# Attention softmax: the shift through PSUM, a ratio in place of the normalised probabilities, and the step loop written out

**Profile.** One profiled execution on the slowest core, in us unless ns is written; L12 is line 12 of the kernel. 1 busy time (PEld: TensorE's weight loads), 2 busy tenths in 40 slices (PEclk: granted clock), 3 DMA queues, 4 the chain that ended last, 5 costly groups with the idle time before them and its releaser, 6 DMA issues.

```text
span 495.2 us, 10197 instructions
## 1 busy us (share of the span) xinstructions
PE 453.9 (92%) x2895; PEld 399.5 (81%) x2896; DVE 297.4 (60%) x796; ACT 209.6 (42%) x560; POOL 276.6 (56%) x321
## 2 busy tenths in 40 slices
PE   5987989886899999999999999999999999999990
PEld 4977989874688888888878888888888888888880
DVE  2688998879866466376437644664764376443440
ACT  1143554652255355355325533553553265323320
POOL 7176576321358568667736772686577367723221
PEclk9698998999999999999999999999999999999995
DMA  7801111149148467556515751665575101211210
GB/s 221 322 1 45 58 50 64 64 111 198 34 97 149 86 107 114 118 97 118 118 32 95 116 116 32 101 114 120 99 117 116 32 11 32 32 33 21 32 21 11
DMA packets 81287, 42.75 MB, mean 86 GB/s; under 512 B 60808, under 2 KB 79120, under 8 KB 81008
## 3 DMA queue, kind: packets, MB, share of 16 engines
q1 hardware_dynamic: 73728, 32.64, 30.0%
q0 software_dynamic: 7088, 9.84, 11.5%
q10 hardware_dynamic: 448, 0.01, 0.1%
HBM read 33.30 MB, written 9.18 MB: 86 GB/s over the span
## 4 chain that ended last, share of the span: by engine, by line
PE 70%; DVE 13%; issue 6%; POOL 4%; DMA 3%; ACT 2%; DVEq 1%; SPq 0%; POOLq 0%
PE bank L1050 60%; PE bank L1047 9%; DMA wo_sb<-in_L_conv_Wo_dram 2%; POOL w_lo L392 2%; DVE s_col L829 1%; POOL out_dram L577 1%; DVE st L739 1%; DMA xg<-normed_tokens,gather_idx 1%; DVE s_neg L840 1%; POOL w2T_lo L392 1%; DVE prob L865 1%; ACT p_col L639 1%; DVE prob L861 1%; DVE s_top L839 1%; ACT p_row L641 1%
## 5 line engine op out<-in xcount | busy, mean ns | idle before, releaser
L1050 PE MATMUL bank<-w_hi,xgT_hi 128*128 128x512 f32 x288 | 122.8, 426 | 4.2 <-issue 4.0
L1050 PE MATMUL bank<-w_lo,xgT_hi 128*128 128x512 f32 x288 | 114.1, 396 | 0.0
L1050 PE MATMUL bank<-w_hi,xgT_lo 128*128 128x512 f32 x288 | 113.4, 394 | 0.0
L982 DVE TENSOR_TENSOR hid<-bank,gated 128x256 f32<-128x256 f32 x144 | 60.1, 417 | 79.3 <-ACT gated L699 79.3
L699 ACT ACTIVATE gated<-bank 128x256 f32<-128x256 f32 x144 | 55.4, 385 | 114.3 <-PE bank L1050 114.0
L986 DVE TENSOR_TENSOR hT_lo<-bank,hT_hi 128x256 fp32r<-128x256 f32 x144 | 59.7, 415 | 67.0 <-ACT hT_hi L703 67.0
L577 POOL DMA_INDIRECT out_dram<-y_sb,scatter_idx x36 | 58.0, 1612 | 74.4 <-DVE y_sb L993 56.1
L1050 PE MATMUL bank<-w2T_hi,hT_hi 128*128 128x256 f32 x288 | 87.0, 302 | 0.9 <-DVE hT_lo L986 0.9
L703 ACT ACTIVATE hT_hi<-bank 128x256 fp32r<-128x256 f32 x144 | 54.9, 382 | 75.4 <-PE bank L1047 75.4
L392 POOL TENSOR_TENSOR w_lo<-wT,w_hi 128x512 fp32r<-128x512 f32 x56 | 78.5, 1720 | 10.7 <-ACT w_hi L681 10.7
L1050 PE MATMUL bank<-w2T_lo,hT_hi 128*128 128x256 f32 x288 | 81.0, 281 | 0.0
(11 more groups left out here) (215 smaller groups left out, 732.1 us busy)
## 6 DMA issues: line engine op xcount, KB each, us to landing
raw<-in_L_ffn_w_dram SPq DMA_DIRECT2D x84, 256.0 KB, 5.0
raw<-in_L_ffn_w_dram SPq DMA_DIRECT2D x3, 1024.0 KB, 13.5
out_dram<-x_sb SPq DMA_DIRECT2D x8, 256.0 KB, 2.1
normed_tokens<-xn SPq DMA_DIRECT2D x8, 256.0 KB, 2.2
x_sb<-in_x_dram SPq DMA_DIRECT2D x2, 512.0 KB, 7.0
x_sb<-in_x_dram SPq DMA_DIRECT2D x1, 1024.0 KB, 11.5
xg<-normed_tokens,gather_idx POOLq DMA_INDIRECT x36
out_dram<-y_sb,scatter_idx POOLq DMA_INDIRECT x36, 3.8
```

Of the source, the lines that this page charges most:

```text
L982: nc.vector.tensor_tensor(hid[q % 2][:], UP[q % 2][:, QW:2 * QW], gated[q % 2][:], ALU.mult).then_inc(hid_ready, 1)
L1050: return nc.tensor.matmul(ps, lhsT, rhs, start=start, stop=stop)
```

**Old kernel.**

| what | value |
|---|---|
| median of 3 runs | 496.86 us (495.28 to 496.86) |
| profiled execution, its own time | 497.0 us |
| its span in the profile | 495.2 us |
| attention stage | to about 108 us of the span |
| TensorE busy | 453.9 us (92%) |
| VectorE busy | 297.4 us (60%) |
| ScalarE busy | 209.6 us (42%) |
| GpSimd busy | 276.6 us (56%) |
| a looped step, 64.79 to 74.25 us | 9.46 us |
| VectorE, TensorE, GpSimd, ScalarE busy in it | 8.99, 8.33, 6.55, 4.87 us |

**Computes.**

```python
xn = layernorm(x)
q, k, v = xn @ Wq.T + bq, xn @ Wk.T + bk, xn @ Wv.T + bv
r_attn = softmax(q k over the row    - dist(w) / (2 sigma^2))
c_attn = softmax(q k over the column - dist(h) / (2 sigma^2))
x = x + (r_attn v + c_attn v) @ Wo.T + bo
t = layernorm(x)
x = x + sum over the top 2 experts of weight * w2 (silu(w1 t) * (w3 t))
```

**Change tried.** The shift of the exponent, cq - (maximum + cq), was made by two operations on all four values of a partition, in SBUF. Now the first writes minus the sum into columns of the PSUM bank of the scores, and the second reads it there; each is done per tile, with cq as the scalar of a partition. The probabilities of the column softmax are no longer divided by their sum: those of the row softmax are multiplied by the ratio of the two sums and added to the unnormalised ones, which go on to the transposes, and the output is multiplied by the reciprocal of the column sum where it joins the residual. The loop over steps 4 to 7 is written out.

```diff
+        TOP = [S[:, 2 * m:2 * m + 2] for m in range(M2)]
...
-            with eng.Fori(2, B // 2) as pair:
-                if ch:
-                    ch.start((pair - 2) * (2 * links) + done)
-                step(pair * 2, 0, NOW | LAST | OLD | OLDEST)
-                step(pair * 2 + 1, 1, NOW | LAST | OLD | OLDEST)
...
+            for i in range(4, B):
+                step(i, i % 2, NOW | LAST | OLD | OLDEST)
...
-                    const = cq[:].broadcast_to([P, M2, 2])
-                    ch.link(nc.vector.tensor_tensor(s_top[:], s_max[:], const, ALU.add))
-                    nc.vector.tensor_tensor(s_neg[:], const, s_top[:], ALU.subtract).then_inc(smax_ready, 1)
+                    for m in range(M2):
+                        ins = nc.vector.tensor_scalar(TOP[m], s_max[:, m, :], cq[:, m, :], -1.0, ALU.add, ALU.mult)
+                    ch.link(ins)
+                    for m in range(M2):
+                        ins = nc.vector.tensor_scalar(s_neg[:, m, :], TOP[m], cq[:, m, :], None, ALU.add)
+                    ins.then_inc(smax_ready, 1)
...
-                    view = x_sb[:, rows2(i - 2), :]
-                    nc.vector.tensor_tensor(view, O[:].rearrange("p (t d) -> p t d", t=M2), view, ALU.add).then_inc(x2_ready, 1)
+                    for m in range(M2):
+                        view = x_sb[:, bass.ds((i - 2) * M2 + m, 1), :].rearrange("p t d -> p (t d)")
+                        last = nc.vector.scalar_tensor_tensor(view, O[:, m * D:(m + 1) * D], p_inv[:, m, 1:2], view, ALU.mult, ALU.add)
+                    last.then_inc(x2_ready, 1)
...
                     for m in range(M2):
-                        ins = nc.vector.tensor_scalar(prob[:, m, :], p_col[:, m, :], p_inv[:, m, 1:2], None, ALU.mult)
+                        ins = nc.vector.tensor_scalar(p_ratio[:, m, :], p_inv[:, m, 0:1], p_sum[:, m, 1:2], None, ALU.mult)
                     ch.link(ins)
                     for m in range(M2):
-                        own = prob[:, m, m * P:(m + 1) * P]
-                        ins = nc.vector.scalar_tensor_tensor(own, p_row[:, m, :], p_inv[:, m, 0:1], own, ALU.mult, ALU.add)
+                        own = p_col[:, m, m * P:(m + 1) * P]
+                        ins = nc.vector.scalar_tensor_tensor(own, p_row[:, m, :], p_ratio[:, m, :], own, ALU.mult, ALU.add)
...
-                            ins = transpose(PT[:, c * IMG + m * P:c * IMG + (m + 1) * P], prob[:, m, c * P:(c + 1) * P])
+                            ins = transpose(PT[:, c * IMG + m * P:c * IMG + (m + 1) * P], p_col[:, m, c * P:(c + 1) * P])
```

More of the change, by code:

```diff
@@ L59 @@
 PAIRS = K * TT // PAIR
-DVE_LINKS = 5
-POOL_LINKS = 4
 ALU = mybir.AluOpType
@@ L204, in build @@
         s_max = sb1("s_max", [P, M2, 2])
-        s_top = sb1("s_top", [P, M2, 2])
         s_neg = sb1("s_neg", [P, M2, 2])
@@ L210, in build @@
         p_inv = sb1("p_inv", [P, M2, 2])
-        prob = sb1("prob", [P, M2, IMG])
+        p_ratio = sb1("p_ratio", [P, M2, 1])
         pT_hi = sb1("pT_hi", [P, M2, IMG], F32R)
@@ L326, in build, with phase1 @@
         START = 16
-        def phase1(eng, step, ch=None, links=0):
+        def phase1(eng, step):
             step(0, 0, NOW)
@@ L334, in phase1 @@
             step(3, 1, NOW | LAST | OLD | OLDEST | START)
-            done = ch.n if ch else 0
-            with eng.Fori(2, B // 2) as pair:
-                if ch:
-                    ch.start((pair - 2) * (2 * links) + done)
-                step(pair * 2, 0, NOW | LAST | OLD | OLDEST)
-                step(pair * 2 + 1, 1, NOW | LAST | OLD | OLDEST)
-                assert not ch or ch.n == 2 * links
-            if ch:
-                ch.start(done + (B - 4) * links)
+            for i in range(4, B):
+                step(i, i % 2, NOW | LAST | OLD | OLDEST)
             step(B, 0, LAST | OLD | OLDEST)
@@ L540, in _ @@
             pool.sem_inc(first_rstd, 1)
-            phase1(pool, step, ch, POOL_LINKS)
+            phase1(pool, step)
             pool.wait_ge(gw_ready, 1)
@@ L884, in first_lo @@
                     prep_lo_unit(dve, nc.vector, u, u, 0, FT)
-            phase1(dve, step, ch, DVE_LINKS)
+            phase1(dve, step)
             def over_experts(ap):
```

**Predicted.** VectorE was taken to bound the attention steps. Shift (4.7 less 0.9), normalisation (1.8 less 0.4) and loop (0.5) summed to 5.7 us, of which TensorE may keep 0.4; forecast 491.5 us, range 489.0 to 494.8.

**Outcome.** The edit saved 0.97% of the run time.

The changed kernel takes 491.73 us in the median of 10 runs (489.47 to 493.22), and the kernel before, timed beside it, 496.61 us (494.36 to 497.9). The ratio is 0.9903, with a 95% interval of 0.9882 to 0.9923: about 4.8 us faster. The profiled execution has a span of 489.8 us, where before it was 495.2 us.

The account below looks back on a forecast made before the run.

Parts of the forecast that it names:

- VectorE sets the pace, and what the steps save reaches the end: Attention stage: VectorE busy 8.7 to 9.0 of 9.2 to 9.5 us a step; later parts unchanged, so savings reach the end.
- The size of the shift: Shift in the eight attention steps: four long steps give 4.7 us, four short operations cost 0.9 us.
- The mechanism: Shift's additions: two-input SBUF operations wait for something shared with GpSimd; forms reading or writing PSUM should escape it.
- The ratio: 0.4 us less work: Normalisation: about 0.4 us less, some 0.23 us a step left by qT_hi; output addition in halves costs about 0.05.
- The loop: 0.5 us: Loop written out: may take away gaps of its first round, about 0.5 us.
- TensorE may keep 0.4 us: TensorE, which already made VectorE wait 1.25 us, may keep 0.4 us of the summed gain.
- The feared way to a slower kernel: TensorE's lower clock in more steps costs 1.3 us or more in each of eight, near 501 us; slower given 0.03.

**Why the prediction was right, and where a step of it was not.**

The main cause of the measured 4.8 us is the shift of the exponent. Before, two additions of 4 elements a partition stood on VectorE's path, and in four of eight steps they took 1.7 to 1.9 us, since the first ended only with GpSimd's multiplication beside it and the second only with GpSimd's addition of the output bias. With the shift alone made by four short operations through PSUM the kernel took 493.17 us, a ratio of 0.9931; with everything but the shift changed it took 494.95 us, a ratio of 0.9985 that can't be told from 1. In the profiles the shift's operations take 3.4 us less in eight steps.

- **VectorE sets the pace, and what the steps save reaches the end.** Right for the steps: from step 1 to step 8 they became 8.1 us shorter, and in a steady step VectorE waited for no other engine. It was only partly right for the end: the emptying of the pipeline took 3.1 us more.
- **The size of the shift: 4.7 us in four steps less 0.9 in the other four, 3.8 in sum.** The stretches from the first operation of the shift to the next other one sum to 8.56 us before and 5.13 us after (eight of about 0.64 us), which is 3.4 us. The estimate of 0.6 us for the four operations was near.
- **The mechanism: operations with two inputs in SBUF share something with GpSimd.** This step was too narrow in two ways. It named only the second addition and GpSimd's addition, but the first, of 0.76 us, ended 0.01 us after GpSimd's multiplication. And two inputs are not needed: with the short one-tensor forms kept but their sum in SBUF, the pairs of operations took up to 2.21 us and ended 0.02 us after GpSimd's addition, and the kernel took 498.36 us. It is PSUM on one side of each operation that escaped the wait. The Trainium skill (SBUF — State Buffer, "Who interferes with whom") says that a VectorE instruction with two SBUF inputs contends with a GpSimd instruction that reads SBUF, and that a tensor_scalar can contend as well, in a mode in which it uses both port pairs. Both are seen here: 1.22 us for one operation of the two-input form, 1.85 us for a pair of the other. That it was that mode is the page's explanation; the traces here show only the waits.
- **The ratio: 0.4 us less work, of which ScalarE's high half of the queries (qT_hi) leaves 0.23 us a step, less 0.05 for the output addition in two halves.** The net of 0.18 us a step was right, since with the old normalisation a step took 8.18 us and with the ratio 8.01. The parts were not: from the reciprocal to the low half (qT_lo) the way fell from 1.40 to 1.15 us, as forecast, but the output addition grew from 0.82 to 1.02 us up to its successor, and 0.12 of these 0.20 us fell into time in which VectorE would have waited for the exponentials. qT_lo started 0.03 us behind the end of qT_hi. The whole times (492.73 us with the old normalisation, 491.73 with the ratio) do not resolve it.
- **The loop: 0.5 us.** Not resolved. The loop written out alone gave 495.65 us, a ratio of 0.9986 with an interval that holds 1; the idle 0.53 us of its first round was gone in the trace.
- **TensorE may keep 0.4 us.** This is the step that failed, though the sum hid it. TensorE first gave and then took. Before, it ran at half clock just ahead of steps 3 and 7 and made VectorE wait 1.36 and 1.25 us; after, it ran at full clock in the profiled execution there, and these 2.6 us were gained. That is in part the luck of one execution: with the old normalisation put back, and with transposes added behind the steps, both with the shift through PSUM, the wait ahead of step 3 was there (1.32 and 1.27 us). Then it ran at half clock from 92 to 95 us and from 99 to 112 us, and the emptying took 18.79 us in place of 15.70. The two nearly cancel, and that is luck: only because of it does a sum that holds 0.4 us for TensorE come near the truth. With transposes for nobody in the last three steps the clock stayed at 1.00, the emptying took 16.22 us, and the kernel 489.92 us.
- **The feared way to a slower kernel: the lower clock in each of eight steps, near 501 us.** It did not come. In the profiled execution none of the steps 1 to 7 ran at the lower clock; it came behind them, where TensorE had stood idle in between.

The terms of the trace, of two profiled executions: 0.6 us up to the start of step 1, of which no run shows the cause. Then 8.1 us in the seven steps from there: 3.8 by the shift's own operations (8.28 to 4.49 us), 2.6 by the waits for TensorE that did not occur, about 1.2 (7 x 0.17) by the ratio, and 0.5 that is left, among it the gap of the loop's first round. Against that stand 3.1 us more in the emptying, 0.4 of them the four short operations of step 8, and 0.1 in the routing. That makes 5.5 us; the two spans differ by 5.4.

What stays open is what decides where the clock falls. Before the change TensorE stood idle in step 8 as well (busy 1.63 of 3 us from 97 to 100 us) and kept its full clock until about 109 us; after it, it was idle for 1.49 us up to 90.36 us and fell some 1.6 us later. The stretch from step 8 to the routing took 15.7 to 16.4 us in the profiled executions of the kernel before, of the loop written out alone and of the short operations with the sum in SBUF, and 17.1 to 18.8 us in the four others without added transposes (that put back the old additions or the old normalisation, that changed the shift alone, or that made the whole change). Whether shorter steps bring this on or the moment of each pause does wasn't separated.

**What to carry to other kernels.**

A tiny operation that takes a microsecond is a wait in disguise: set its end beside the ends on the neighbour engine, and if they agree to some hundredths, change where the operands lie before you change the arithmetic. Here changing the form of the operation without the place made things worse, and one operand in PSUM cured it. When a pipeline's steps get shorter, compare the granted clock of the stretch that empties it as well, since a filling of work for nobody may give back what was lost there.

**What the runs showed of the hardware.**

- VectorE's one-tensor operations of 2 elements a partition, which read and write SBUF, wait for GpSimd operations of 512 elements: a pair took 1.85 and 2.21 us in place of 0.36 us. Its first operation ended 0.02 us after a GpSimd multiplication of 1.04 us, and its second 0.02 us after the addition of 1.29 us that followed. Pairs of the same forms with one side in PSUM took 0.34 or 0.35 us beside them.
- Not every GpSimd instruction makes VectorE wait. A power of 2 elements (0.71 us, from 52.71 in the kernel before) ran beside two VectorE operations with two SBUF inputs that started at 53.10 and took their usual 0.61 us.
- The granted clock was 1.00 over the whole emptying in the profiled execution with 28 more transposes in the pauses, and 0.77 in that without. The Trainium skill (TensorE: Matmul & The Clock Gate, "What's actually happening") says that activity is what releases the throttle, and this agrees. The six runs with the transposes lay within 0.36 us of each other (489.76 to 490.12), the ten of the changed kernel within 3.75 us.
